# Value products of an attention stage in two halves per group of four units

**Profile.** The page is one execution under the profiler, slowest core; times in us unless marked ns, Lnnn a source line. Parts: engine busy times, 40 slices in busy tenths (PEclk is TensorE's granted clock), DMA queues, the critical chain, the costliest instruction groups (busy, mean ns, idle before and its releaser), DMA issues.

```text
span 749.0 us, 10794 instructions
## 1 busy us (share of the span) xinstructions
PE 568.8 (76%) x3479; PEld 255.0 (34%) x3479; DVE 582.8 (78%) x1228; ACT 415.5 (55%) x793; POOL 133.2 (18%) x197
## 2 busy tenths in 40 slices
PE   2502796845889999999999999999882328998940
PEld 1201474432411222222222222222332327987830
DVE  7969939568698999999999999999247684655527
ACT  3790561321415888888888888888871102433310
POOL 2000000000830000000000000000000046777730
PEclk9855698976956999999999999999996557999985
DMA  9200000000760020201002010200010001112242
GB/s 351 123 0 0 1 1 0 1 0 21 221 179 1 2 44 2 44 2 29 17 2 44 2 43 2 44 2 2 2 29 0 28 1 42 51 53 53 52 118 81
DMA packets 27287, 31.65 MB, mean 42 GB/s; under 512 B 3968, under 2 KB 23552, under 8 KB 26720
## 3 DMA queue, kind: packets, MB, share of 16 engines
q1 hardware_dynamic: 24736, 25.84, 11.6%
q0 software_dynamic: 2496, 5.12, 2.6%
HBM read 19.81 MB, written 10.94 MB: 41 GB/s over the span
## 4 chain that ended last, share of the span: by engine, by line
PE 56%; DVE 18%; POOL 6%; issue 3%; ACT 3%; DMA 2%; SPq 1%; POOLq 0%; ACTq 0%; DVEq 0%
PE bank L1363 17%; PE banks L1350 11%; PE bank L1311 11%; DVE MX L786 3%; POOL moe_out L498 3%; POOL ARENA L493 3%; ACT ARENA L1082 2%; PE bank L1429 2%; PE banks L1435 2%; DVE TM L541 2%; PE bank L1446 1%; DVE X L579 1%; PE bank L1320 1%; DVE ARENA L885 1%; DVE ST L561 1%
## 5 line engine op out<-in xcount | busy, mean ns | idle before, releaser
L786 DVE TENSOR_REDUCE MX<-banks 128x1 f32<-128x1024 f32 x256 | 301.2, 1218 | 23.6 <-PE banks L1350 21.8
L1082 ACT ACTIVATE ARENA<-bank 128x512 f32<-128x512 f32 x512 | 268.3, 602 | 40.3 <-PE bank L1311 39.5
L1311 PE MATMUL bank<-ARENA,KS 51*128 51x512 bf16 x512 | 174.2, 388 | 5.1 <-ACT ARENA L1082 3.5
L1350 PE MATMUL banks<-KS,ARENA 48*128 48x512 bf16 x512 | 157.9, 404 | 5.1 <-DVE MX L786 4.2
L1363 PE MATMUL bank<-ARENA 128*9 128x512 f32 x1024 | 134.7, 598 | 0.7 <-ACT ARENA L1082 0.7
L1350 PEld LDWEIGHTS banks<-KS,ARENA 48*128 48x128 bf16 x512 | 30.0, 95 | 144.5 <-DVE MX L786 129.0
L1311 PEld LDWEIGHTS bank<-ARENA,KS 51*128 51x128 bf16 x512 | 46.1, 94 | 80.8 <-ACT ARENA L1082 60.2
L462 POOL TENSOR_TENSOR XN<-XS,RDEN 128x128 f32<-128x128 f32 x16 | 6.5, 407 | 297.1 <-DVE RDEN L776 297.1
L1141 ACT ACTIVATE ARENA<-bank 128x384 f32<-128x384 f32 x39 | 19.2, 491 | 46.3 <-PE bank L1429 46.3
L493 POOL DMA_INDIRECT ARENA<-moe_in,GIX x39 | 39.8, 1020 | 22.5 <-issue 11.0
L1149 ACT ACTIVATE ARENA<-bank,ARENA 128x128 f32<-128x128 f32 x39 | 14.3, 368 | 49.1 <-PE bank L1446 49.1
(11 more groups left out here) (266 smaller groups left out, 732.1 us busy)
## 6 DMA issues: line engine op xcount, KB each, us to landing
KS<-k_stacks SPq DMA_DIRECT2D x16, 192.0 KB, 3.4
ARENA<-q_stacks SPq DMA_DIRECT2D x32, 96.0 KB, 3.5
k_stacks<-ARENA SPq DMA_DIRECT2D x8, 256.0 KB, 2.9
ARENA<-moe_out SPq DMA_DIRECT2D x8, 256.0 KB, 5.4
WD<-in_wd SPq DMA_DIRECT2D x1, 1536.0 KB, 18.5
q_stacks<-ARENA SPq DMA_DIRECT2D x4, 384.0 KB, 3.0
WG<-in_wg SPq DMA_DIRECT2D x1, 1408.0 KB, 13.4
WU<-in_wu SPq DMA_DIRECT2D x1, 1408.0 KB, 16.4
```

The costliest lines, as they stand in the source:

```text
L786: dve.tensor_reduce(MX[:, rnd % 2, side, m:m + 1], PS[pair % 2], AXX, ALU.max, negate=True)\
L1082: ins = act.activation(PT[u % NPT], o[:, :], ACT.Exp, scale=SCALE)
L1311: ins = pe.matmul(o[:, :], KS[row:row + MROW + 3, g % 2, slot, kt * P:(kt + 1) * P], QS[row:row + MROW + 3, g % 2, rnd % QPB, slot, :], st ...
L1350: ins = pe.matmul(PS[pair % 2][:, kk * CH:(kk + 1) * CH], QS[rows, g % 2, half, slot, t * P:(t + 1) * P], KS[rows, g % 2, slot, kk * CH:(k ...
```

**Timings so far.**

| | before |
|---|---|
| median of 3 runs | 748.19 us |
| profiled execution: own time, span | 750.95 us, 749.0 us |
| TensorE matmul busy | 568.8 us (76%), 3479 instructions |
| VectorE busy | 582.8 us (78%) |
| ScalarE busy | 415.5 us (55%) |
| granted TensorE clock, mean | 0.864 |

**Computes.**

```python
q = _apply_rope((x @ Wq.T + bq).reshape(B, L, H, hd), cos, sin)
k = _apply_rope((x @ Wk.T + bk).reshape(B, L, H, hd), cos, sin)
v = (x @ Wv.T + bv).reshape(B, L, H, hd)
scores = jnp.einsum('bqhd,bkhd->bhqk', q, k) / np.sqrt(hd)
attn = jax.nn.softmax(scores, axis=-1)
out = jnp.einsum('bhqk,bkhd->bqhd', attn, v).reshape(B, L, D)
```

**Change tried.** A call of `weigh` makes two of the four matmuls of a group. The first half is issued behind the second weights matmul of the following group, the second half behind the fourth; before, all four were issued behind the third. The semaphore `av_steps` counts halves, and ScalarE's waits for a free buffer PT and for the finished round are rewritten for that. ScalarE copies bank 7 out two units later (SLOTS is 2, HG is 4).

```diff
@@ ScalarE
                     u = op[1]
                     if u >= NPT:
-                        act.wait_ge(S("av_steps"), (u - NPT) // HG + 1)
+                        act.wait_ge(S("av_steps"), (u - NPT) // SLOTS + 1)
...
             def evacuate(rnd):
-                act.wait_ge(S("av_steps"), TB * (rnd + 1))
+                act.wait_ge(S("av_steps"), 2 * TB * (rnd + 1))
...
-                if u % UNITS == 2 and u >= UNITS:
+                if u % UNITS == HG and u >= UNITS:
                     evacuate(u // UNITS - 1)
@@ TensorE
-            def weigh(k):
+            def weigh(k, half):
 
                 rnd, kt = k // TB, k % TB
                 g = rnd // QPB
-                pe.wait_ge(*used(("weights", HG * (k + 1) - 1)))
-                if kt == 0 and rnd >= 1:
+                pe.wait_ge(*used(("weights", HG * k + SLOTS * (half + 1) - 1)))
+                if kt == 0 and half == 0 and rnd >= 1:
                     pe.wait_ge(S("o_evacuated"), rnd)
-                for j in range(HG):
+                for j in range(SLOTS * half, SLOTS * (half + 1)):
                     ins = pe.matmul(bank[7][32 * j:32 * j + VW, :], VS[:, g // NG * TB + kt, g % NG * HG + j, :],
                                     PT[(HG * k + j) % NPT], start=kt == 0, stop=kt == TB - 1)
                 ins.then_inc(S("av_steps"), 1)
@@
-                if u >= HG and u % HG == 2:
-                    weigh(u // HG - 1)
+                if u >= HG and u % SLOTS == 1:
+                    weigh(u // HG - 1, u % HG // SLOTS)
                 if u + AHEAD < ROUNDS * NSIDE:
                     maximum(u + AHEAD)
...
-            weigh(NU // HG - 1)
+            for half in range(2):
+                weigh(NU // HG - 1, half)
```

**After the run.** Run time went up by 19.2%.

The changed kernel takes 892.48 us (median of 4 runs, 892.32 to 893.91) against 748.15 us (median of 4) for the kernel before: a ratio of 1.192 (95% interval 1.190 to 1.195), 144 us more. The forecast was slower, 858 us with 832 to 880 as its range; the time lies above that range.

The account below looks back on a forecast made before the run. Three engines run almost without pause in the attention stage; the split puts TensorE's second value burst on the path that sets the end. A group goes from 2.44 to about 3.3 us, 0.86 x 128 = 110 us: 858 us, range 832 to 880.

Parts of the forecast that it names:

- Main cause: Attention stage, value matmuls: the split lets only two of a group's four run side by side, so the group pays nearly one burst more.
- The term of the burst: Value matmuls on TensorE: the passes of one don't get shorter, so each half takes 0.90 to 0.97 us.
- the later copy of the value bank: Later evacuation of the value bank: acts on waits of tenths of a microsecond per round, lost in the rest.
- 0.86 us net per group: Attention stage: a group goes from 2.44 to about 3.3 us on the path that sets the end, 0.86 x 128 = 110 us.
- break-up: TensorE, between value bursts and score matmuls: splitting the burst adds about 0.1 us of turnaround per group.
- the lost partners of score matmuls: TensorE: some score matmuls that overlap in pairs lose their partner; no size given.
- the give-back: TensorE no longer waits for VectorE or ScalarE, which gives back 0.1 to 0.2 us per group.
- Length of the stage: Attention stage, from about 245 to 557 us: 128 groups of 2.44 us make its 312 us.
- The named way to a time that is not slower: Burst length goes by instruction count (0.12 us each): a half takes 0.5 us, kernel 745 us; chances faster 0.02, same 0.03.

**Why the prediction was right in direction and short by 34 us.**

**Main cause, forecast and shown: only two value matmuls stand together, where four did.** The four value matmuls of a group write at partitions 0, 32, 64 and 96 of a bank. Issued together, as one burst, they take 0.97 us; two of them take 0.96 us. Splitting them across the score matmuls therefore pays the burst twice, 128 times 0.95 = 122 of the 144 us: TensorE's busy time with value products rose from 134.7 to 264.1 us with count and mean duration unchanged. With the two halves as separate calls but adjacent, and ScalarE's copy of the bank at its old place, the kernel took 749.68 us, no difference to before. With two separated halves of all four heads and half the columns, it took 761.54 us, and a half 0.55 us. So the loss comes from issuing two matmuls where four could run side by side, and not from the call or the count of instructions; two bursts in place of one cost only 0.12 us per group there, the interruption included.

The Trainium skill, on the page "TensorE: Matmul & The Clock Gate", section "Measured speedup vs the span model", gives a packed set one matmul's duration plus some 4 ns for each further tile. An estimate from that figure makes a half 8 ns shorter than the whole. The traces agree: 0.96 against 0.97 us.

**The term of the burst was right, at its upper end.** The forecast was 0.90 to 0.97 us for a half; it was 0.96 us.

**The step that failed: that the later copy of the value bank acts on tenths of a microsecond per round and is lost.** The forecast put it at nothing and gave no working. TensorE waited 1.05 us for the copy in each of 15 rounds, 15.8 us. With the copy one unit earlier in the changed kernel the wait was 0.3 us in all and the time 877.37 us, inside the forecast's range of 832 to 880. In the kernel before, the late copy alone cost 9.4 us. What the step left out is ScalarE's queue: an exponential of 0.6 us goes ahead of a copy of 0.6 us, while the next product had come one unit nearer and the last had moved one unit back.

**The term that was mis-sized: 0.86 us net per group, 110 us.** The measured net, without the wait at the round's end, is 0.99 us (3.65 - 2.53 - 0.13), 127 us. The forecast added nearly one more burst and 0.1 us of break-up and took off 0.1 to 0.2 us, as TensorE would no longer wait for VectorE and ScalarE; it gave the lost partners of score matmuls no price. The second burst is 0.95 us by itself, so everything else together was forecast at some 0.09 us less per group and came out at 0.04 us more. The break-up is as forecast: the first score matmul behind a burst holds the chain of waits for 0.33 us and a later one for 0.21 us, so one more break adds about 0.11 us. The waits did go: the maxima matmuls and their weight loads waited 133.2 us for VectorE before and 27.0 us after. But the room was not won. From one burst to the next the score part was about 1.47 us before, waits included (2.44 - 0.97), and is 1.50 us now (twice 0.75). By these numbers the give-back was below what the break-up took, about 0.07 us (an estimate: 0.11 less 0.04). Lost partners do not explain it in the stretches shown: eight score matmuls of a group start at six instants in both kernels, two of them pairs. With each half behind the maxima matmul, all eight ran in pairs, the score part was 0.54 us per half, and the kernel took 841.14 us, 51 us less than the change; that is what the chosen order leaves unused.

The shortfall is then 17 us of the group's term (127 against 110) and 16 us of the copy, 33 of the 34 us. Either alone would have left the forecast's sum within its range (874 or 875 us).

**Length of the stage.** The forecast had a stage from 245 us and 2.44 us per group. Value products begin at 234.7 us, and a group takes 2.53 us with what a round adds. The difference of the two kernels doesn't hang on it.

The named way to a time that is not slower (a burst's length by its count of instructions) did not occur: half the instructions took the same time.

**What to carry to other kernels.**

Where matmuls of few output rows stand at different 32-partition places, read their busy time and not the mean times the count, and keep them together: here a burst cost as much as two of its four members, so splitting it by members doubled it, while splitting it by columns cost little (0.12 us per group). Before matmuls are put in a new place, look in the timeline which of their neighbours start in the same instant, before and after: an order that leaves every neighbour its partner was worth 51 us here. When a producer's drain is moved in one engine's order, lay its place in that engine's queue, with the work ahead of it, against the consumer's next use in the other queue.

**What the runs showed of the hardware.**

Two float32 matmuls of 9 output rows and 512 columns, in two passes each, take 0.96 us at the granted clock of 1.00, four take 0.97 us, and four of 256 columns take 0.55 us. A 48-row and a 51-row score matmul on different halves of the array's rows start together when adjacent. Two such pairs ahead of a burst take 0.54 us; in the change, where three of the four matmuls read the same half, one pair and two single matmuls take 0.75 us. The pair there, the two maxima matmuls at 401.98 us, is not adjacent in the program: its second member starts ahead of the weights matmul (402.20 us) that is issued before it. ScalarE's lag behind TensorE was long enough that a copy placed two units ahead of the bank's next use in program order still made TensorE wait 0.68 us.
